# First attention's tail: two normalising divisions folded into one reciprocal

### Which function is being tuned?

```python
scores = jnp.einsum('bhsd,bhtd->bhst', q, k) / scale
...
scores = jnp.clip(scores, -50.0, 50.0)
probs = jax.nn.softmax(scores, axis=-1)
...
probs = probs / (probs.sum(axis=-1, keepdims=True) + 1e-08)
ctx = jnp.einsum('bhst,bhtd->bhsd', probs, v)
ctx = ctx.transpose(0, 2, 1, 3).reshape(B, S, H)
delta = _nan_clean(ctx @ Wo.T + bo)
```

### Which lines change?

With d the sum of the exponentials, the kernel before computes r = 1/d, then u = 1/(d*r + 1e-8), then num * r * u. The kernel after computes t = d*1e-8 + d in one instruction, then 1/t, then num * (1/t). The tile `unit` goes and `twice_den`, of the same size, comes.

```diff
-        self.num, self.den, self.rden, self.unit = (s.sb(n, [128, self.NB * S]) for n in ("num", "den", "rden", "unit"))
+        self.num, self.den, self.rden, self.twice_den = (s.sb(n, [128, self.NB * S]) for n in ("num", "den", "rden", "twice_den"))
...
         link(nc.vector.tensor_copy(self.den[:], self.out_ps[:, 256:256 + self.NB * S]))
-        link(nc.vector.reciprocal(self.rden[:], self.den[:]))
-
-        link(nc.vector.tensor_tensor(self.unit[:], self.den[:], self.rden[:], ALU.mult))
-        link(nc.vector.tensor_scalar(self.unit[:], self.unit[:], 1e-8, None, ALU.add))
-        link(nc.vector.reciprocal(self.unit[:], self.unit[:]))
-        link(nc.vector.tensor_tensor(self.num[:], self.num[:], self.rden[:], ALU.mult))
+        link(nc.vector.scalar_tensor_tensor(self.twice_den[:], self.den[:], 1e-8, self.den[:], ALU.mult, ALU.add))
+        link(nc.vector.reciprocal(self.rden[:], self.twice_den[:]))
         nc.vector.tensor_tensor(self.oT[:, :, 0:S], self.num[:].rearrange("p (k q) -> p k q", q=S),
-                                self.unit[:].rearrange("p (k q) -> p k q", q=S), ALU.mult).then_inc(self.taken, 1)
+                                self.rden[:].rearrange("p (k q) -> p k q", q=S), ALU.mult).then_inc(self.taken, 1)
```

### What did one profiled run look like?

The page is one execution under the profiler, slowest core; times in us unless marked ns, Lnnn a source line. Parts: engine busy times, 40 slices in busy tenths (PEclk is TensorE's granted clock), DMA queues, the critical chain, the costliest instruction groups (busy, mean ns, idle before and its releaser), DMA issues.

```text
span 627.1 us, 11563 instructions; the slowest of 8 cores (620.3 to 627.1 us)
## 1 busy us (share of the span) xinstructions
PE 580.6 (93%) x4383; PEld 314.6 (50%) x4383; DVE 422.7 (67%) x713; ACT 390.1 (62%) x687; POOL 174.2 (28%) x166
## 2 busy tenths in 40 slices
PE   5987999999999999999999999759999999998897
PEld 2665544465565444444444444334555555555442
DVE  1366546051244459998998998968899998997442
ACT  4145341952453566777777777430999999999631
POOL 2000000000010004445454454451344444444200
PEclk9999896999999999999999999959999999999999
DMA  8972450009943012565654654684444444439103
GB/s 216 276 188 73 120 152 0 1 1 244 229 105 131 4 50 75 186 157 150 199 142 155 203 147 135 151 199 143 120 115 117 123 123 125 124 103 337 40 3 103
DMA packets 51337, 82.52 MB, mean 132 GB/s; under 512 B 6046, under 2 KB 38207, under 8 KB 51282
## 3 DMA queue, kind: packets, MB, share of 16 engines
q1 hardware_dynamic: 51282, 81.77, 46.3%
HBM read 62.98 MB, written 18.49 MB: 130 GB/s over the span
## 4 chain that ended last, share of the span: by engine, by line
PE 79%; DVE 11%; DMA 3%; ACT 3%; issue 3%; POOL 0%; SPq 0%; DVEq 0%; ACTq 0%; POOLq 0%
PE banks L1409 25%; PE banks L1757 12%; PE banks L1791 7%; PE banks L344 4%; PE banks L364 3%; PE banks L1055 3%; PE banks L1419 3%; PE banks L77 2%; PE banks L1802 2%; DVE x_largest L1902 2%; PE banks L625 2%; PE banks L630 2%; PE banks L893 2%; PE banks L639 2%; DVE x_r8T L1916 2%
## 5 line engine op out<-in xcount | busy, mean ns | idle before, releaser
L1409 PE MATMUL banks<-k_wkv,k_ctx 128*125 128x512 f32 x384 | 170.4, 593 | 1.3 <-ACT banks L1472 1.3
L1902 DVE TENSOR_REDUCE x_largest<-banks 112x1 f32<-112x500 f32 x192 | 122.6, 674 | 11.7 <-PE banks L1757 10.1
L1871 ACT ACTIVATE x_steps<-banks,x_bias,q_pair_scale 112x1000 uint16<-112x1000 f32 x96 | 113.8, 1185 | 24.1 <-PE banks L1757 20.1
L1757 PE MATMUL banks<-x_kS,q_qS 96*112 96x500 bf16 x384 | 111.3, 385 | 1.7 <-DVE x_largest L1902 1.3
L1409 PEld LDWEIGHTS banks<-k_wkv,k_ctx 128*125 128x125 f32 x384 | 69.5, 188 | 78.8 <-issue 78.6
L1893 POOL TENSOR_TENSOR x_v<-values,k_row 125x256 f16<-125x256 f32 x96 | 67.5, 724 | 98.7 <-PE banks L1802 97.9
L1547 POOL TENSOR_TENSOR k_k<-k_scale,k_whole 125x1536 f32<-125x1536 f32 x15 | 42.1, 2809 | 105.3 <-DVE k_whole L1592 105.3
L1791 PE MATMUL banks<-ident,x_steps 112*128 112x112 bf16 x768 | 53.3, 212 | 6.3 <-DVE x_r8T L1916 3.5
L1544 POOL TENSOR_TENSOR k_part<-k_rest,k_part 128x750 bf16<-128x750 f32 x30 | 47.3, 1577 | 40.2 <-ACT k_part L1492 35.5
L1791 PEld LDWEIGHTS banks<-ident,x_steps 112*128 112x128 bf16 x768 | 43.8, 99 | 28.4 <-issue 12.8
L1479 ACT ACTIVATE k_k<-banks 125x512 f32<-125x512 f32 x48 | 28.7, 597 | 46.1 <-PE banks L1409 46.1
(11 more groups left out here) (284 smaller groups left out, 789.7 us busy)
## 6 DMA issues: line engine op xcount, KB each, us to landing
x_kS<-k_parts SPq DMA_DIRECT2D x47, 375.0 KB, 3.7
k_parts<-k_part SPq DMA_DIRECT2D x45, 375.0 KB, 4.3
k_ctx<-in_all_ctxT SPq DMA_DIRECT2D x16, 750.0 KB, 5.6
w_in<-in_f_w_in SPq DMA_DIRECT2D x20, 384.0 KB
w_down<-in_f_w_down SPq DMA_DIRECT2D x20, 192.0 KB
w_in<-in_f_w_in SPq DMA_DIRECT2D x10, 352.0 KB
w_in<-in_f_w_in SPq DMA_DIRECT2D x6, 512.0 KB
w_down<-in_f_w_down SPq DMA_DIRECT2D x10, 176.0 KB
```

The lines of the kernel that those rows point to most:

```text
L1409: last = nc.tensor.matmul(self.kv_ps[t // 2 % self.PAIR_RING][:, t % 2, :], self.ctx[s % self.CTX_RING][:, c, j * KP:(j + 1) * KP], self.w ...
L1757: return self.P.nc.tensor.matmul(bank, self.queries.qS[:, g // self.NC, :], slot[:, at:at + KC], start=True, stop=True)
L1871: nc.scalar.activation(self.steps[g % 2][:, 0:self.CHUNK].rearrange("p (k n) -> p k n", k=2), self.score_ps[g % 2], ACT.Exp, bias=self.bia ...
L1902: nc.vector.tensor_reduce(self.largest[:, p % 2, 2 * c + k:2 * c + k + 1], self.first_bank(g, k), X_AXIS, ALU.max).then_inc(self.max_done, 1)
```

### How long did it take before?

| | us |
|---|---|
| time, median of 3 runs | 629.84 (628.18 to 630.35) |
| time of the profiled execution | 628.89 |
| its span, slowest core (core 1) | 627.1 |
| spans of all cores | 620.3 to 627.1 |
| PE busy | 580.6 (93%) |
| DVE busy | 422.7 (67%) |
| ACT busy | 390.1 (62%) |
| POOL busy | 174.2 (28%) |

### What was predicted before the run?

The prediction took VectorE's dependent chain, with TensorE idle behind it, to set the stage's end: 2.33 (chain) + 1.39 (clock) = 3.7 us, 629.84 - 3.7 = 626.1; predicted 626.2 us, range 623.8 to 628.6.

### Did it help?

Run time went down by 0.59%.

| | before | after |
|---|---|---|
| time, median of 9 runs, us | 628.74 | 625.51 |
| time of the profiled execution, us | 628.89 | 626.85 |
| span of the slowest core, us | 627.1 (core 1) | 625.0 (core 7) |
| spans of all cores, us | 620.3 to 627.1 | 615.2 to 625.0 |
| PE busy / DVE busy, us | 580.6 / 422.7 | 580.8 / 420.8 |

The ratio after to before is 0.9941, with a 95% interval of 0.9922 to 0.996: faster by 0.6%, or 3.7 us of 629 (2.5 to 4.9). The medians of the table lie 3.2 us apart, which is inside that interval. The ratios compare undisturbed runs alone: two of the nine of before (over 660 us) are left out, and in the experiments one of the 23 of before (640.51) and two of the twelve with the padded chain (over 644).

The account below looks back on a forecast made before the run.

Parts of the forecast that it names:

- The chain's price: VectorE's chain before the output projection: 2.65 us of steps removed, one 0.40 us step added, 2.33 us shorter with gaps.
- That the chain is on the path: Tail of the first attention: TensorE waits for VectorE's chain, busy 0.06 us in 60.00:63.30; L671 starts when it ends.
- The clock's price: Output projection L671 behind the shorter wait: clock stays up on most cores, 3.34 - 1.95 = 1.39 us more.
- That some cores might not keep their clock: At the output projection: clock gain not certain on every core; a core that had kept its clock gains 2.33 alone.
- That later stages pass the gain on: Stages behind the first attention have TensorE or VectorE chains within the core, so start earlier by what is saved.
- The stated risk: Behind the change: another lower-clock stretch on the slowest core takes the gain back, about 630.5 us; within 0.3% 0.16, slower 0.04.

### Why the forecast of a gain held, and where its terms were off

**The main cause.** The kernel became faster by 0.6% (ratio 0.9941, 0.9922 to 0.996) because VectorE's chain between the sum of the exponentials and the output projection lost 2.3 us, and because TensorE, which waits for that chain, now idles 0.9 us and not 3.24 us and so keeps its full clock (1.00, 2.4 GHz) through the output projection, which then takes 1.95 us and not 3.34. The number that shows that the length of the chain is behind all of it: with VectorE's steps padded back to the old length, and the new arithmetic kept, the kernel took as long as before (ratio 0.9999, 0.998 to 1.0019). The number that shows the clock part: with the old chain untouched and TensorE kept busy by 12 spare matmuls, the kernel was already faster (ratio 0.9971, 0.9953 to 0.9989), and the output projection took 1.95 us on all eight cores. The chain's own part was not measured alone. The trace has it at the place of the change (2.33 us), and at the end it is what is left between the two ratios, about 0.3%, whose intervals overlap a little.

**How near the number came.** The forecast was 626.2 us; the median was 625.51. A part of that nearness is luck. The interval of the gain is 2.5 to 4.9 us wide, the forecast started from a median of three runs (629.84) where nine runs gave 628.74, its sum of 3.7 us left out 0.25 us at the place of the change, and in the profiled executions some 2 us were lost again further on. The steps behind the number are judged one by one.

**The chain's price.** The forecast took the removed steps from their rows, 0.40, 0.29, 1.56 and 0.40 us, put the new multiply-add at the 0.40 of a plain multiply of the same size, and arrived at 2.33 us. The multiply-add took 0.40 us, and the stretch from the copy of the sum to the start of the output projection went from 5.21 to 2.88 us, shorter by 2.33. On core 6, which had had its full clock before, the stretch from that copy to the next attention's first score matmul went from 29.2 to 26.8 us. This term held.

**That the chain is on the path.** TensorE was busy 0.06 us in the 3.30 us ahead of the output projection, and the projection started 0.04 us after the chain's last step. This held too: every core gained at least 2.4 us from the copy to the next attention's scores.

**The clock's price was set too small.** The forecast put it at 3.34 - 1.95 = 1.39 us, the difference of the 16 matmuls on a core that had lost its clock and one that hadn't. It left out what still ran at the lower level behind them. In the slowest core's chain the spare matmul behind the projection went from 0.54 to 0.32 us, and the next projection piece from 1.71 to 1.68 us. With both, the clock part of the slowest core is 1.39 + 0.22 + 0.03 = 1.64 us, and 2.33 + 1.64 = 3.97 us against the 4.0 us (30.8 to 26.8) read between the copy and the next attention's scores. The forecast sum of 3.7 us was low by these 0.25 us. On other cores the projection alone misleads more. Core 2's took 2.38 us, 0.43 over the fast price, but the next projection piece behind it took 2.67 us against 1.68, and with the spare matmul that is 1.64 us again. Core 7 lost 1.73 us in the projection and 1.09 us behind it, 2.8 us in all. With the old chain and 12 spare matmuls in the wait this part came by itself: 29.1 us up to the scores on all eight cores, against 30.5 to 31.9 us before on the seven cores that had lost their clock.

**That some cores might not keep their clock** was stated as open. All eight kept it in this place. With a multiply and an add put back into the short chain, so that TensorE idled 1.65 us, seven of eight did.

**How a low clock comes about.** In the traces the granted clock stands at 1.00 or at 0.50; a stretch that reads 0.55 holds some of both. Behind a wait of 3.2 us it fell on fifteen of sixteen cores (the kernel before and the padded one), behind 0.9 us on none of eight. Behind 1.65 us it fell on core 5 and not on core 4, with the same work and the same idle time. The Trainium skill, "TensorE: Matmul & The Clock Gate", section "What's actually happening", says that the gate has two states, half rate and full rate, that it follows how busy TensorE has been, and that what it watches isn't aligned with the kernel. The two states agree with these traces, and so does the second point for this wait. The third is in keeping with cores 5 and 4, but no run here tries it by itself. A later fall, near 90 us, came with no such wait before it, as is told below.

**That later stages pass the gain on.** The forecast said that the stages behind start earlier by what is saved. Up to the next attention that is so. At the end it shows only over many runs, or as an average: the mean of the eight cores' spans fell from 623.7 to 621.0 us. In the profiled executions the slowest core's first score matmul came at 88.9 us before and 84.8 us after, 4.1 us sooner, but the spans are 627.1 and 625.0, 2.1 us apart; 2.0 us were lost behind it. The cores of one execution differ by more than the whole gain, and the slowest of them have the lowest clocks, though not strictly in order. Four of the kernel after:

```profile
core 1: 617.7 us, clock 0.991
...
core 5: 625.0 us, clock 0.973
core 6: 615.2 us, clock 0.986
core 7: 625.0 us, clock 0.977
```

That the later low stretches set this spread is read from these clocks and not shown by an experiment. It would account for an interval of 2.5 to 4.9 us at the end, where the gain at the place of the change reads 3.6 to 4.0 us on six cores of the one profiled execution, and 2.4 and 5.1 us on the other two.

**The stated risk**, one more stretch at the lower level on the slowest core and a time of about 630.5 us, didn't come about in the median. The later low stretches were there before and are still there: the one near 90 us on six of the eight cores before and on five after, the one behind 400 us on all eight in both.

### What carries over to other kernels?

When TensorE waits for a chain on another engine, price the wait twice: once as its length, and once as the matmuls behind it that run at the lower clock, up to the point where the granted clock is back at 1.00. Look at the granted clock of every core in that stretch, since a core that kept it shows the fast price of the same matmuls (1.95 against 3.34 us here). Compare whole stretches and not the first matmuls alone, since the fall can come late: in the kernel before, core 2's projection lost 0.43 us, and the way to the next scores 1.6. Where the chain can't be shortened, a fill of spare matmuls alone takes the second part (1.7 us on most cores here, for 12 of them in a wait of 3.2 us); a reciprocal is the first step to look for in such a chain, at 1.56 us against 0.40 us for a multiply of the same 128x224 tile.

### What did the runs show of the hardware that had not been expected?

The clock can fall where TensorE is nearly full, and it can do so on one core and not on another that does the same. In the kernel after it fell near 90 us on five cores (0, 3, 5, 6, 7) and stayed at 1.00 on three. Take core 1 and then core 7, in windows around the first score matmuls of the second attention (stretch, length, PE busy, granted clock, DMA share, GB/s):

```profile
84.00:88.00 4.00, 3.28 (x20) 1.00 0.79 185
88.00:92.00 4.00, 4.00 (x18) 1.00 0.01 4
92.00:96.00 4.00, 4.00 (x16) 1.00 0.00 0
```

```profile
84.00:88.00 4.00, 3.28 (x20) 1.00 0.73 179
88.00:92.00 4.00, 4.00 (x16) 0.96 0.02 4
92.00:96.00 4.00, 4.00 (x14) 0.50 0.00 0
```

Both idled 0.72 us in the first 4 us, at most 0.56 us at a time, and were busy throughout the next 8. Core 1 stayed at 2.4 GHz and core 7 fell to 1.2 GHz in the midst of its work. From the first score matmul to the first matmul of the last attention's keys core 1 took 122.3 us and core 7 125.0 us. Why the clock falls there, with no idle stretch as long as the one that was removed, stays open.
